# Two chunks of output rows multiplied side by side in the first sweep of a graph network kernel

## The chip, the core and the metric

One core of one Trainium2 chip. The metric is device time in microseconds (us). TensorE (PE, with its weight loads PEld) multiplies, VectorE (DVE) and ScalarE (ACT) work elementwise, GpSimd (POOL) and SyncE (SP) issue transfers here.

## The reference

```python
h = jnp.maximum(_layernorm(x, axis=-1), 0.0)
x = x + h @ W_self.T + (adj @ h) @ W_neigh.T + b
h = jnp.maximum(_layernorm(x, axis=-1), 0.0)
g = jax.nn.relu(adj @ (h @ W1) + b1)
g = jax.nn.relu(adj @ (g @ W2) + b2)
x = x + g
```

x is 8192x128 and adj 8192x8192, both float32. The time lies in three products of adj with an 8192x128 matrix, here called three sweeps (0, 1, 2).

## The kernel before, in words

**Tiling.** adj is cut into 8x8 blocks of 1024x1024. A block is named (i, j): i is the chunk of 1024 output rows, j the chunk of 1024 rows of the right-hand matrix (h, "the rows of x"). It comes as four tiles of 1 MB, each two slabs of 128x1024. To keep float32 accuracy each slab is split in two: ACT copies it to a rounded `a_high` (L429), DVE subtracts to get `a_rest` (L581). The rows are split the same way, once per half block (at slabs 0 and 4), into `g_high` (L435) and `g_rest` (L585). PE then does three products per slab, high x high, rest x high and high x rest, of two 512-column halves each: 6 matmuls (L800) into `lead_acc`, `side_acc` or `work_ps`.

**Order.** `plan()` (L51) lists the chunks: 0 to 7 are sweep 0, 8 to 15 sweep 1 (rows in reverse), 16 to 23 sweep 2. A block of kind SHARED is loaded and split once and multiplied twice: with h of this sweep into `lead_acc`, and with h of the next into `side_acc`. LEAD_ONLY blocks go to `lead_acc` alone. Chunk 0 has eight LEAD_ONLY blocks. Chunk 1 has three LEAD_ONLY blocks, (1, 0) as SHARED, and four more LEAD_ONLY ones. Chunk 2 has eight blocks of which (2, 0) and (2, 1) are SHARED.

**Rings.** Four slabs of `a_high` and `a_rest` (DEPTH = 4): ACT may split slab n only after PE has used slab n - 4 (`slab_used`). Four 1 MB tiles: SP reloads a tile after DVE has split its second slab (`rest_ready`). All engines run their instructions in order; what else they do is hung between the slabs by `steps_after`, one per engine (L458 ACT, L637 DVE, L808 PE).

**Steps named below.** In chunk 0: `x_stats` and `variance` (bn_stats L525, bn_aggr L534, DVE) of a coming chunk of x; `deviation` (ACT, square root); `row_shift` (DVE); `norm_x` (ACT, L391, eight slabs), which makes h of the next block; `turn` (PE transposes of h, L745), `save_turned` (ACT, L406), `self_term` (PE, h times W_self, L752), `save_self` (ACT, L410). When a chunk's products are done: `save_sum` (ACT, L417), `apply_weights` (PE, 16 matmuls, L752), `first_output` (DVE, L574), which makes x of the second layer, then `x1_stats`, `variance`, `deviation`, `row_shift`, `norm_x1`. `base_plus_x` and the bias (DVE, L563, L567) prepare what `first_output` adds. In chunk 1 the first output of chunk 0 gets x and bias added after it (L665, L567).

```python
for u in range(SLABS):
    pe.wait_ge(rest_ready, blk.n * SLABS + (u + 1))
    for g, acc, opens in accs:
        for w, a in ((g_high, a_high), (g_high, a_rest), (g_rest, a_high)):
```

Of the kernel before, what the change touches and what calls it, by code (L numbers as in the profile page):

```python
# [50 lines left out]
def plan():  # L51


    chunks = []
    for i in range(CHUNKS):
        lead, side = (i, 0, i, 1, LEAD_ONLY), (i, 0, 0, 1, SHARED)
        if i == 0:
            runs = [(CHUNKS, [lead])]
        elif i <= 2:

            first = 3 if i == 1 else 1
            rest = CHUNKS // 2 + first + 1
            runs = [(first, [lead]), (1, [side]), (rest - i - first, [(i, 0, i + first, 1, LEAD_ONLY)]),
                    (i - 1, [(i, 0, 1, 1, SHARED)]), (CHUNKS - rest, [(i, 0, rest, 1, LEAD_ONLY)])]
# [38 lines left out]
def straight_blocks(c):  # L103


    return CHUNKS if c == 0 else 2 if c < 2 * CHUNKS else 1
# [15 lines left out]
UNITS = 2 * CHUNKS + 1  # L122

# [11 lines left out]
def build(nc, adj_t, x_rows, consts, out_rows):  # L135
# [10 lines left out]
    def ends_with_extra(c):  # L146
        return chunks[c][2][-1][1][-1][-1] == EXTRA

    lead_ends = starts[1:]
    lead_ends[CHUNKS - 1] -= LATE  # L150
# [20 lines left out]
    with ExitStack() as ctx:  # L171
# [63 lines left out]
        first_x1_has_x = sem("first_x1_has_x")  # L235
# [3 lines left out]
        first_x1_ready = sem("first_x1_ready")  # L239
# [45 lines left out]

        def splits_g(c):
            return c <= 2 * CHUNKS
# [56 lines left out]
        def _(pool):  # L344
# [12 lines left out]
            for i in range(CHUNKS):  # L357
                pool.wait_ge(applied_saved, i + 1)
                if i == 0:
                    pool.wait_ge(first_x1_ready, 1)  # L360
                pool.dma_start(x1_dram[i], x_buf[:, i % 2]).then_inc(x1_stored[i % 2], 16)
# [18 lines left out]
        def _(act):  # L380
# [38 lines left out]
            def split_block(blk):  # L419
                a, b = places(blk, chunks[blk.chunk][0])  # L420
                for u in range(SLABS):
                    if u % PER_TILE == 0:
                        if blk.chunk == EARLY:
                            act.wait_ge(early_loaded[u // PER_TILE], 16)
                        else:
                            act.wait_ge(tile_loaded[u // PER_TILE], blk.n * 16 + (16 if blk.chunk < EARLY else 0))
                    if blk.chunk > 0 or blk.slab > 0 or u >= DEPTH:
                        act.wait_ge(slab_used, blk.n * SLABS + (u + 1 - DEPTH))
                    nc.scalar.activation(a_high[:, u % DEPTH], slab_of(blk, u), ACT.Copy).then_inc(high_ready, 1)  # L429
                    if u % HALF == 0 and splits_g(blk.chunk):  # L430
# [27 lines left out]
            def steps_after(c, slab):  # L458
                if c == 0:
                    b, u = slab // SLABS, slab % SLABS  # L460
                    if b == 0:
                        if u == 1:
                            norm_x(1, 0, HALF_CHUNK[1])
                        if u == 2:
                            deviation(2, range(SLABS))
                        if u >= 4:
                            norm_x(2, 1, range(2 * u - 8, 2 * u - 6))
                    elif b + 1 < CHUNKS:
                        if u == 1:
# [3 lines left out]
                    if u == 4 and b >= 1:  # L473
                        save_self(b - 1)
                    if u == 7:
                        save_turned(b)
                elif c < CHUNKS:
                    if slab == 3:
                        save_sum(c - 1)
                    if c == 1:  # L480
                        if slab == 4:
                            save_self(CHUNKS - 1)
                        if slab == 17:
                            deviation(ln1_unit(0), range(SLABS))
                        if 19 <= slab <= 22:
                            norm_x1(0, range(2 * slab - 38, 2 * slab - 36))
# [33 lines left out]
        def _(dve):  # L520
# [28 lines left out]
            def x1_stats(c, slabs):  # L549
                if c:  # L550
                    dve.wait_ge(applied_saved, c + 1)
                else:
                    dve.wait_ge(first_x1_ready, 1)
# [12 lines left out]
            def plus_bias(rows, sweep):  # L566
                return nc.vector.tensor_tensor(by_slab(rows), by_slab(rows), bias_rows(sweep), ALU.add)  # L567
# [9 lines left out]
            def split_block(blk):  # L577
                a, b = places(blk, chunks[blk.chunk][0])
                for u in range(SLABS):
# [3 lines left out]
                    if u % HALF == 0 and splits_g(blk.chunk):  # L583
                        dve.wait_ge(g_high_ready, blk.n * 2 + (u // HALF + 1))
# [11 lines left out]
            def finish_sum(c, some=slice(0, R)):  # L596
# [4 lines left out]
                if sweep == 1 and i == 0:  # L601
# [35 lines left out]
            def steps_after(c, slab):  # L637
                if c == 0:
                    b, u = slab // SLABS, slab % SLABS
                    if b == 0:  # L640
                        if u == 0:
                            row_shift(1, HALF_CHUNK[1])
                        if u == 1:
                            x_stats(1, range(SLABS))
                            variance(2, range(SLABS))
                        if u == 3:
                            row_shift(2, range(SLABS))
                        if u >= 4:
                            x_stats(2, range(2 * u - 8, 2 * u - 6))
                        if u == 7:  # L650
                            variance(3, range(SLABS))
                    else:
                        if u == 2 and b + 1 < CHUNKS:
                            row_shift(ln_unit(b + 1), range(SLABS))
                        if b + 2 < CHUNKS:
                            x_stats(b + 2, range(u, u + 1))
                            if u == 7:
                                variance(ln_unit(b + 2), range(SLABS))
                elif c < CHUNKS:
                    if c == 1:  # L660
                        if slab == 7:
                            first_output(0)
                        if slab == 9:
                            dve.wait_ge(applied_saved, 1)
                            nc.vector.tensor_tensor(x_buf[:, 0], x_buf[:, 0], x_raw[:, chunk_cols(0)], ALU.add  # L665
                                                    ).then_inc(first_x1_has_x, 1)
                        if slab == 11:
                            dve.wait_ge(first_x1_has_x, 1)
                            plus_bias(x_buf[:, 0], 0).then_inc(first_x1_ready, 1)
                        if slab == 13:  # L670
                            x1_stats(0, HALF_CHUNK[0])
                        if slab == 15:
                            x1_stats(0, HALF_CHUNK[1])
                            variance(ln1_unit(0), range(SLABS))
                        if slab == 18:
                            row_shift(ln1_unit(0), range(SLABS))
                        if slab == 26:
                            base_plus_x(1)
                        if slab == 28:
                            dve.wait_ge(base_has_x, 1)  # L680
                            plus_bias(base[:, chunk_cols(1)], 0).then_inc(base_ready, 2)
                    else:
# [9 lines left out]
                        if slab == 14:  # L692
                            dve.wait_ge(base_has_x, c)
                            plus_bias(base[:, chunk_cols(c)], 0).then_inc(base_ready, 1)
# [28 lines left out]
            for c in range(len(chunks)):  # L723
                if c == 1:
                    dve.wait_ge(consts_loaded, 16)
# [13 lines left out]
        def _(pe):  # L739
# [22 lines left out]
            def apply_weights(c):  # L762
                pe.wait_ge(sum_ready, c + 1)
                if c:
                    pe.wait_ge(applied_saved, c)
                if extras_before[c + 1]:
# [3 lines left out]
            def product_block(blk):  # L770
# [5 lines left out]
                if blk.kind == LEAD_ONLY:  # L776
# [31 lines left out]
            def steps_after(c, slab):  # L808
                if c == 0:
                    b, u = slab // SLABS, slab % SLABS  # L810
                    if u == 2:
                        turn(b)
                    if u == 7:
                        self_term(b)
                elif c < CHUNKS:
# [10 lines left out]
            for c in range(len(chunks)):  # L826
                if c == 1:
                    pe.wait_ge(turned_saved, CHUNKS)
# [34 lines left out]
```

## Time and profile before

| what | before |
|---|---|
| median of 3 runs | 2209.52 us (2209.31 to 2209.58) |
| profiled execution: time, span | 2209.47 us, 2207.7 us |
| PE busy | 2172.8 us, 98% of the span |
| DVE, ACT busy | 1665.9 us (75%), 1419.1 us (64%) |
| splits of slabs (L429, L581) | 1104 each |
| splits of rows (L435, L585) | 262 each |
| TensorE clock granted | 1.0 of full speed (2.4 GHz) in nearly all slices |
| moved by DMA | 596.10 MB, 270 GB/s over the span |

Busy time of PE includes matmuls that wait for their operands, so the kernel is read here by when matmuls start: the distance between the starts of two blocks, against that of a block in which nothing waits. Times of rows count from the start of the span. Of the 1104 slabs eight are split out of another buffer late in the kernel (1096 + 8).

### The profile page before, as it was taken

Reading aid. Unit: us, or ns where it says so; the run is one execution under the profiler, and the core shown is the slowest. Engines: PE = TensorE matmul, PEld = TensorE weight load, DVE = VectorE, ACT = ScalarE, POOL = GpSimd, SP = SyncE. Lnnn points to the kernel's source line nnn. Section 1 sums busy time; section 2 is a strip of 40 time slices with the busy share of each in tenths; the row PEclk is TensorE's granted clock in tenths of the full one; section 3 lists DMA queues with packets and bytes.
Section 4 is the critical chain, followed back from the end, with each engine's and each line's share of the span. In section 5 each row is a group of like instructions: output and inputs, shape, how many; then the busy total and the mean of one; then the engine's idle time right before and its main releaser. Section 6 shows DMA issues by size and latency. Waiting matters only on the chain.

```text
span 2207.7 us, 27659 instructions
## 1 busy us (share of the span) xinstructions
PE 2172.8 (98%) x9792; PEld 1790.8 (81%) x9792; DVE 1665.9 (75%) x1750; ACT 1419.1 (64%) x1559; POOL 18.4 (1%) x40
## 2 busy tenths in 40 slices
PE   7999999999999999999999999999999999999999
PEld 5777888888888888888788888888888888888887
DVE  7888878787676665775886868686777768677698
ACT  8977767676565564564765656565565656556575
POOL 0000000000000000000000000000000000000000
PEclk9999999999999999999999999999999999999999
DMA  8887888776666565665876767676777767778795
GB/s 333 301 303 297 318 305 312 266 290 254 265 261 240 204 250 196 228 261 202 295 287 239 289 242 289 240 294 235 273 269 262 267 236 293 264 289 304 288 354 205
DMA packets 84256, 596.10 MB, mean 270 GB/s; under 512 B 9360, under 2 KB 9360, under 8 KB 13520
## 3 DMA queue, kind: packets, MB, share of 16 engines
q1 hardware_dynamic: 79488, 575.70, 70.3%
q0 software_dynamic: 4688, 19.34, 2.4%
q8 instruction: 49, 0.80, 0.1%
q14 instruction: 31, 0.25, 0.0%
HBM read 586.61 MB, written 8.39 MB: 270 GB/s over the span
## 4 chain that ended last, share of the span: by engine, by line
PE 87%; DVE 6%; ACT 4%; issue 2%; DMA 1%; SPq 0%; DVEq 0%; ACTq 0%
PE lead_acc L800 45%; PE side_acc L800 26%; PE work_ps L800 13%; DVE a_rest L581 3%; ACT a_high L429 2%; PE work_ps L752 2%; ACT h_all L391 1%; DVE g_rest L585 1%; DMA a_ring<-in_adj_t 1%; DVE stats L525 1%; DVE x_buf L574 0%; DVE mean_var L534 0%; ACT h_all L410 0%; PE side_acc L752 0%; ACT g_high L435 0%
## 5 line engine op out<-in xcount | busy, mean ns | idle before, releaser
L581 DVE TENSOR_TENSOR a_rest<-a_ring,a_high 128x1024 fp32r<-128x1024 f32 x1096 | 1316.3, 1221 | 516.8 <-ACT a_high L429 505.9
L429 ACT ACTIVATE a_high<-a_ring 128x1024 fp32r<-128x1024 f32 x1096 | 1150.6, 1057 | 717.1 <-PE side_acc L800 599.6
L800 PE MATMUL lead_acc<-a_high,g_high 128*128 128x512 f32 x1744 | 546.7, 395 | 27.0 <-DVE g_rest L585 20.5
L800 PE MATMUL lead_acc<-a_rest,g_high 128*128 128x512 f32 x1744 | 538.5, 390 | 0.0
L800 PE MATMUL lead_acc<-a_high,g_rest 128*128 128x512 f32 x1744 | 538.1, 390 | 0.0
L800 PEld LDWEIGHTS lead_acc<-a_high,g_high 128*128 128x128 f32 x1744 | 321.6, 188 | 107.6 <-issue 21.3
L800 PEld LDWEIGHTS lead_acc<-a_rest,g_high 128*128 128x128 f32 x1744 | 327.9, 188 | 69.1
L800 PEld LDWEIGHTS lead_acc<-a_high,g_rest 128*128 128x128 f32 x1744 | 327.9, 188 | 69.0
L800 PE MATMUL side_acc<-a_high,g_high 128*128 128x512 f32 x896 | 276.8, 390 | 2.7 <-DVE a_rest L581 1.7
L800 PE MATMUL side_acc<-a_rest,g_high 128*128 128x512 f32 x896 | 276.0, 389 | 0.0
L800 PE MATMUL side_acc<-a_high,g_rest 128*128 128x512 f32 x896 | 275.9, 389 | 0.0
L585 DVE TENSOR_TENSOR g_rest<-h_all,g_high 128x512 fp32r<-128x512 f32 (+1 forms) x262 | 236.9, 904 | 0.0
L435 ACT ACTIVATE g_high<-h_all 128x512 fp32r<-128x512 f32 (+3 forms) x262 | 207.4, 792 | 0.0
L800 PEld LDWEIGHTS side_acc<-a_high,g_high 128*128 128x128 f32 x896 | 167.5, 188 | 39.9 <-DVE a_rest L581 3.9
L800 PEld LDWEIGHTS side_acc<-a_rest,g_high 128*128 128x128 f32 x896 | 168.2, 188 | 35.1
L800 PEld LDWEIGHTS side_acc<-a_high,g_rest 128*128 128x128 f32 x896 | 168.2, 188 | 35.1
L800 PE MATMUL work_ps<-a_high,g_high 128*128 128x512 f32 x432 | 133.7, 391 | 0.0
L800 PE MATMUL work_ps<-a_rest,g_high 128*128 128x512 f32 x432 | 133.1, 389 | 0.0
L800 PE MATMUL work_ps<-a_high,g_rest 128*128 128x512 f32 x432 | 133.0, 389 | 0.0
L800 PEld LDWEIGHTS work_ps<-a_high,g_high 128*128 128x128 f32 x432 | 80.6, 188 | 18.0 <-DVE g_rest L585 1.6
L800 PEld LDWEIGHTS work_ps<-a_rest,g_high 128*128 128x128 f32 x432 | 81.1, 188 | 17.0
L800 PEld LDWEIGHTS work_ps<-a_high,g_rest 128*128 128x128 f32 x432 | 81.1, 188 | 16.9
(50 smaller groups left out, 443.1 us busy)
## 6 DMA issues: line engine op xcount, KB each, us to landing
a_ring<-in_adj_t SPq DMA_DIRECT2D x548, 1024.0 KB, 4.9
x_rows<-x_buf POOLq DMA_DIRECT2D x8, 512.0 KB, 5.3
h_all<-in_adj_t POOLq DMA_DIRECT2D x4, 1024.0 KB, 5.8
part<-in_x_rows POOLq DMA_DIRECT2D x7, 512.0 KB, 6.4
out_rows<-o_buf POOLq DMA_DIRECT2D x7, 512.0 KB, 4.5
h_all<-x_rows POOLq DMA_DIRECT2D x6, 512.0 KB, 3.6
part<-in_x_rows SPq DMA_DIRECT2D x2, 256.0 KB, 3.1
out_rows<-o_buf SPq DMA_DIRECT2D x2, 256.0 KB, 2.0
```

The lines of the kernel that those rows point to most:

```text
L391: a = nc.scalar.activation(out[:, slab_cols(s)], rows[:, slab_cols(s)], ACT.Relu, bias=shift[:, s:s + 1], scale=inv[:, s:s + 1])
L429: nc.scalar.activation(a_high[:, u % DEPTH], slab_of(blk, u), ACT.Copy).then_inc(high_ready, 1)
L435: nc.scalar.activation(g_high[:, a:b, u:u + HALF].rearrange("p g s f -> p g (s f)"), h_all[:, a:b, bass.ds(blk.j * R + u * F, HALF * F)], ...
L525: bn = nc.vector.bn_stats(stats[:, s], rows[:, slab_cols(s)])
L581: rest = nc.vector.tensor_tensor(a_rest[:, u % DEPTH], slab_of(blk, u), a_high[:, u % DEPTH].bitcast(F32), ALU.subtract)
L585: rest = nc.vector.tensor_tensor(g_rest[:, a:b, u:u + HALF].rearrange("p g s f -> p g (s f)"), h_all[:, a:b, bass.ds(blk.j * R + u * F, HA ...
L752: mm = nc.tensor.matmul(out[:, slab_cols(s)], turned_rows[:, s * P:(s + 1) * P], w, start=True, stop=True)
L800: mm = nc.tensor.matmul(acc[:, cols(half)], w[:, g, u], a[:, u % DEPTH, cols(half)], start=opens and u == 0 and (w, a) == (g_high, a_high) ...
```

## The change

Chunks 0 and 1 become one chunk of 16 blocks: (0, j) and (1, j) follow each other for j = 0 to 7, into the two halves of `lead_acc`. The rows of x are split for the first of the two only. Chunk 1 is empty. Block (1, 0) is no longer SHARED, so it is loaded again in sweep 1, as a second LEAD_ONLY block of chunk 14. The steps of chunk 0 are spread over the 16 slabs of a pair of blocks; norm_x goes one slab at a time. base_plus_x and the bias of chunks 0 and 1 move into the pairs, so that the first output needs no x and bias after it. What follows the end of chunk 0 and of chunk 1 now stands near or in chunk 2.

```diff
         if i == 0:
-            runs = [(CHUNKS, [lead])]
-        elif i <= 2:
...
+            runs = [(CHUNKS, [(0, 0, 0, 1, LEAD_ONLY), (1, 0, 0, 1, LEAD_ONLY)])]
+        elif i == 1:
+            runs = []
+        elif i == 2:
+            runs = [(2, [lead]), (1, [side]), (2, [(i, 0, i + 2, 1, LEAD_ONLY)]),
+                    (1, [(i, 0, 1, 1, SHARED)]), (2, [(i, 0, i + 4, 1, LEAD_ONLY)])]
...
-        runs = [(1, [(i, 0, i, 1, LEAD_ONLY)]),
+        runs = [(2 if i == 1 else 1, [(i, 0, i, -1, LEAD_ONLY)]),
...
+def splits_rows(blk):
+    return blk.chunk <= 2 * CHUNKS and not (blk.chunk == 0 and blk.rows == 1)
...
+STATS_AT = {1: 0, 2: 1, 3: 2, 5: 3, 6: 4, 7: 5, 9: 6, 10: 7}
+NORM_AT = {5: 0, 6: 1, 8: 2, 9: 3, 10: 4, 11: 5, 12: 6, 13: 7}
+PAIR = 2 * SLABS
...
+    lead_ends[0] -= 1
...
             def steps_after(c, slab):
                 if c == 0:
-                    b, u = slab // SLABS, slab % SLABS
+                    b, u = slab // PAIR, slab % PAIR
...
-                        if u == 2:
+                        if u == 13:
                             deviation(2, range(SLABS))
-                        if u >= 4:
-                            norm_x(2, 1, range(2 * u - 8, 2 * u - 6))
+                        if u >= 14:
+                            norm_x(2, 1, HALF_CHUNK[u - 14])
...
-                        if 3 <= u <= 6:
-                            norm_x(ln_unit(b + 1), b + 1, range(2 * u - 6, 2 * u - 4))
+                        if u in NORM_AT:
+                            norm_x(ln_unit(b + 1), b + 1, range(NORM_AT[u], NORM_AT[u] + 1))
...
+                    if slab == SLABS * lead_ends[0] + 3:
+                        save_sum(0)
...
+                        if u == 13 and b in (3, 5):
+                            base_plus_x((b - 3) // 2)
+                        if u == 13 and b in (4, 6):
+                            add_base_bias((b - 4) // 2)
+                    if slab == PAIR * CHUNKS - 1:
+                        first_output(0)
...
+                if c == 0:
+                    accs = [(LEAD[0], lead_acc[:, blk.rows], blk.slab == SLABS * blk.rows)]
...
-                    if u == 7:
+                    if u == 10:
                         self_term(b)
+                    if slab == SLABS * lead_ends[0] + 3:
+                        apply_weights(0)
```

On ACT, in a block of chunk 0 before: from `deviation` on, the norm_x steps (`h_all<-part`) come in twos, the first right after the slab that follows `row_shift` on DVE.

```order
L383 ACTIVATE dev<-mean_var,eps_col 128x8
L429 ACTIVATE a_high<-a_ring 128x1024 x2
L391 ACTIVATE h_all<-part,shift,inv 128x128 x2
L429 ACTIVATE a_high<-a_ring 128x1024
L435 ACTIVATE g_high<-h_all 128x512
L391 ACTIVATE h_all<-part,shift,inv 128x128 x2
L410 ACTIVATE h_all<-side_acc 128x1024
L429 ACTIVATE a_high<-a_ring 128x1024
L391 ACTIVATE h_all<-part,shift,inv 128x128 x2
```

The same stretch of ACT in a pair of the change (line numbers are ten higher):

```order
L393 ACTIVATE dev<-mean_var,eps_col 128x8
L439 ACTIVATE a_high<-a_ring 128x1024 x3
L445 ACTIVATE g_high<-h_all 128x512
L439 ACTIVATE a_high<-a_ring 128x1024
L401 ACTIVATE h_all<-part,shift,inv 128x128
L439 ACTIVATE a_high<-a_ring 128x1024
L401 ACTIVATE h_all<-part,shift,inv 128x128
L439 ACTIVATE a_high<-a_ring 128x1024
L416 ACTIVATE o_buf<-work_ps 128x1024
```

The first norm now has four slabs between it and `deviation` instead of two, and one norm stands between two slabs instead of two; `save_self` (`h_all<-side_acc`) has moved to slab 14 of the pair.

On DVE, the end of chunk 0 and the first slabs of chunk 2 in the change (`x_buf<-work_ps` is first_output):

```order
L589 TENSOR_TENSOR x_buf<-work_ps,h_all 128x1024
L596 TENSOR_TENSOR a_rest<-a_ring,a_high 128x1024
L600 TENSOR_TENSOR g_rest<-h_all,g_high 128x512
L596 TENSOR_TENSOR a_rest<-a_ring,a_high 128x1024
L539 BN_STATS stats<-x_buf 128x6 x4
L596 TENSOR_TENSOR a_rest<-a_ring,a_high 128x1024
L539 BN_STATS stats<-x_buf 128x6 x4
L548 BN_AGGR mean_var<-stats 128x2 x8
...
L589 TENSOR_TENSOR x_buf<-work_ps,h_all 128x1024
L596 TENSOR_TENSOR a_rest<-a_ring,a_high 128x1024
L539 BN_STATS stats<-x_buf 128x6 x4
L596 TENSOR_TENSOR a_rest<-a_ring,a_high 128x1024
```

Both first outputs and both sets of statistics of the second layer stand within the 13 slabs from the last of chunk 0 to slab 11 of chunk 2; before, those of chunk 0 stood in chunk 1 and those of chunk 1 in chunk 2.

## Rows read from the trace of the kernel before

**Rows 1.** Timeline of PE: start us, length us, engine, line, out<-in, count.
```profile
12.95 1.19 PE L800 MATMUL lead_acc<-a_high,g_high 128*128 128x512 f32 x2 [12.95 <-DVE g_rest L585]
...
134.59 0.71 PE L800 MATMUL lead_acc<-a_high,g_high 128*128 128x512 f32 x2
...
230.40 0.62 PE L800 MATMUL lead_acc<-a_high,g_high 128*128 128x512 f32 x2
...
241.28 0.62 PE L800 MATMUL lead_acc<-a_high,g_high 128*128 128x512 f32 x2
...
353.73 0.62 PE L800 MATMUL lead_acc<-a_high,g_high 128*128 128x512 f32 x2
```

**Rows 2.** Timeline of PE: third slab, turn, self_term, and a block with apply_weights.
```profile
18.20 0.73 PE L800 MATMUL lead_acc<-a_high,g_high 128*128 128x512 f32 x2
...
19.69 1.03 PE L745 MATMUL work_ps<-identity,h_all 128*128 128x128 f32 x8
20.48 0.71 PE L800 MATMUL lead_acc<-a_high,g_high 128*128 128x512 f32 x2
...
27.41 1.95 PE L752 MATMUL side_acc<-consts_sb,o_buf 128*128 128x128 f32 x16
...
2088.01 0.62 PE L800 MATMUL lead_acc<-a_high,g_high 128*128 128x512 f32 x2
...
2100.69 0.62 PE L800 MATMUL lead_acc<-a_high,g_high 128*128 128x512 f32 x2
```

**Rows 3.** Timeline of ACT in block 3 of chunk 0.
```profile
62.64 0.88 ACT L391 ACTIVATE h_all<-part,shift,inv 128x128 f32<-128x128 f32 x2 [1.44 <-DVE shift L545]
63.42 1.05 ACT L429 ACTIVATE a_high<-a_ring 128x1024 fp32r<-128x1024 f32 x1
64.38 0.61 ACT L435 ACTIVATE g_high<-h_all 128x512 fp32r<-128x512 f32 x1
64.89 0.86 ACT L391 ACTIVATE h_all<-part,shift,inv 128x128 f32<-128x128 f32 x2
65.66 1.01 ACT L410 ACTIVATE h_all<-side_acc 128x1024 f32<-128x1024 f32 x1
66.57 1.05 ACT L429 ACTIVATE a_high<-a_ring 128x1024 fp32r<-128x1024 f32 x1
```

**Rows 4.** Timeline of DVE in the same block: row_shift, and the last statistics with variance.
```profile
62.21 0.19 DVE L543 RECIPROCAL inv<-dev 128x8 f32<-128x8 f32 x1
...
62.52 0.28 DVE L525 BATCH_NORM_STATS2 stats<-part 128x6 f32<-128x128 f32 x1
...
72.22 0.29 DVE L525 BATCH_NORM_STATS2 stats<-part 128x6 f32<-128x128 f32 x1
...
73.10 1.20 DVE L581 TENSOR_TENSOR a_rest<-a_ring,a_high 128x1024 fp32r<-128x1024 f32 x1
```

**Rows 5.** Timeline of DVE in chunk 1, where DVE never waits.
```profile
154.05 0.68 DVE L585 TENSOR_TENSOR g_rest<-h_all,g_high 128x512 fp32r<-128x512 f32 x1
154.65 1.22 DVE L581 TENSOR_TENSOR a_rest<-a_ring,a_high 128x1024 fp32r<-128x1024 f32 x1
155.78 0.86 DVE L525 BATCH_NORM_STATS2 stats<-x_buf 128x6 f32<-128x128 f32 x4
156.57 2.34 DVE L581 TENSOR_TENSOR a_rest<-a_ring,a_high 128x1024 fp32r<-128x1024 f32 x2
```

**Rows 6.** Timeline of PE in chunk 1: a matmul that waited, and the next.
```profile
162.13 0.73 PE L800 MATMUL lead_acc<-a_high,g_high 128*128 128x512 f32 x2 [1.29 <-DVE g_rest L585]
162.71 0.62 PE L800 MATMUL lead_acc<-a_rest,g_high 128*128 128x512 f32 x2
```

**Rows 7.** Timeline of ACT: the first slab copied after the block start at 230.40.
```profile
230.60 1.06 ACT L429 ACTIVATE a_high<-a_ring 128x1024 fp32r<-128x1024 f32 x1 [0.30 <-PE lead_acc L800]
```

**Rows 8.** Windows: length, busy us of five engines, PEclk, DMA share, GB/s.
```profile
29.15:134.60 105.45, 100.93 (x507) 79.92 (x506) 89.43 (x164) 95.63 (x140) 1.58 (x3) 1.00 0.82 303
...
219.50:230.40 10.90, 10.90 (x49) 9.01 (x48) 10.63 (x11) 9.32 (x10) 0.00 (x0) 1.00 0.99 387
```

**Rows 9.** Waits of ACT in sweep 0 (13 to 360): us, times, longest.
```profile
ACT a_high L429 <- DMA a_ring<-in_adj_t: 1.1, 1, 1.1
```

More of the change, by code:

```diff
@@ L57, in plan @@
         if i == 0:
-            runs = [(CHUNKS, [lead])]
-        elif i <= 2:
[L61 to L64, printed above, removed]
+            runs = [(CHUNKS, [(0, 0, 0, 1, LEAD_ONLY), (1, 0, 0, 1, LEAD_ONLY)])]
[4 more added lines that the diff above has]
+                    (1, [(i, 0, 1, 1, SHARED)]), (2, [(i, 0, i + 4, 1, LEAD_ONLY)])]
         elif i == CHUNKS - 1:
@@ L122, with rows_split @@
 UNITS = 2 * CHUNKS + 1
+def splits_rows(blk):
+    return blk.chunk <= 2 * CHUNKS and not (blk.chunk == 0 and blk.rows == 1)
+def rows_split(blk):
+    return blk.n // 2 if blk.chunk == 0 else blk.n + -CHUNKS
+STATS_AT = {1: 0, 2: 1, 3: 2, 5: 3, 6: 4, 7: 5, 9: 6, 10: 7}
+NORM_AT = {5: 0, 6: 1, 8: 2, 9: 3, 10: 4, 11: 5, 12: 6, 13: 7}
+PAIR = 2 * SLABS
 def g_count(sweep, j, kind):
@@ L146, in ends_with_extra @@
     def ends_with_extra(c):
-        return chunks[c][2][-1][1][-1][-1] == EXTRA
+        return c != 1 and chunks[c][2][-1][1][-1][-1] == EXTRA
     lead_ends = starts[1:]
+    lead_ends[0] -= 1
     lead_ends[CHUNKS - 1] -= LATE
@@ L429, in split_block @@
                     nc.scalar.activation(a_high[:, u % DEPTH], slab_of(blk, u), ACT.Copy).then_inc(high_ready, 1)
-                    if u % HALF == 0 and splits_g(blk.chunk):
+                    if u % HALF == 0 and splits_rows(blk):
                         if blk.chunk == 0 and blk.slab == 0:
@@ L470, in steps_after @@
                             deviation(ln_unit(b + 1), range(SLABS))
-                        if 3 <= u <= 6:
-                            norm_x(ln_unit(b + 1), b + 1, range(2 * u - 6, 2 * u - 4))
-                    if u == 4 and b >= 1:
-                        save_self(b - 1)
+                        if u in NORM_AT:
+                            norm_x(ln_unit(b + 1), b + 1, range(NORM_AT[u], NORM_AT[u] + 1))
                     if u == 7:
                         save_turned(b)
+                    if u == 14:
+                        save_self(b)
+                    if slab == SLABS * lead_ends[0] + 3:
+                        save_sum(0)
                 elif c < CHUNKS:
@@ L479, in steps_after @@
                         save_sum(c - 1)
[L480 to L483, printed above, removed]
+                    if c == 2:
+                        if slab == 5:
                             deviation(ln1_unit(0), range(SLABS))
-                        if 19 <= slab <= 22:
-                            norm_x1(0, range(2 * slab - 38, 2 * slab - 36))
+                        if 7 <= slab <= 14:
+                            norm_x1(0, range(slab - 7, slab - 6))
+                        if slab == 16:
+                            deviation(ln1_unit(1), range(SLABS))
+                        if 18 <= slab <= 21:
+                            norm_x1(1, range(2 * slab - 36, 2 * slab - 34))
                     else:
@@ L549, in x1_stats @@
             def x1_stats(c, slabs):
[L550 to L553, printed above, removed]
+                dve.wait_ge(applied_saved, c + 1)
                 slab_stats(ln1_unit(c), x_buf[:, c % 2], slabs)
@@ L564, in base_plus_x, with add_base_bias @@
                                         ).then_inc(base_has_x, 1)
-            def plus_bias(rows, sweep):
-                return nc.vector.tensor_tensor(by_slab(rows), by_slab(rows), bias_rows(sweep), ALU.add)
+            def add_base_bias(i):
+                dve.wait_ge(base_has_x, i + 1)
+                if i == 0:
+                    dve.wait_ge(consts_loaded, 16)
+                rows = by_slab(base[:, chunk_cols(i)])
+                nc.vector.tensor_tensor(rows, rows, bias_rows(0), ALU.add).then_inc(base_ready, 1)
             def first_output(c):
@@ L582, in split_block @@
                                                    a_high[:, u % DEPTH].bitcast(F32), ALU.subtract)
-                    if u % HALF == 0 and splits_g(blk.chunk):
-                        dve.wait_ge(g_high_ready, blk.n * 2 + (u // HALF + 1))
+                    if u % HALF == 0 and splits_rows(blk):
+                        dve.wait_ge(g_high_ready, rows_split(blk) * 2 + (u // HALF + 1))
                         rest = nc.vector.tensor_tensor(
@@ L600, in finish_sum @@
                 acc = lead_acc[:, c % 2, some]
-                if sweep == 1 and i == 0:
+                if sweep == 1 and i <= 1:
                     nc.vector.tensor_copy(s_buf[:, some], acc).then_inc(sum_ready, 1)
@@ L638, in steps_after @@
                 if c == 0:
-                    b, u = slab // SLABS, slab % SLABS
+                    b, u = slab // PAIR, slab % PAIR
                     if b == 0:
@@ L642, in steps_after @@
                             row_shift(1, HALF_CHUNK[1])
-                        if u == 1:
-                            x_stats(1, range(SLABS))
+                        if 4 <= u <= 11:
+                            x_stats(1, range(u - 4, u - 3))
+                        if u == 11:
                             variance(2, range(SLABS))
-                        if u == 3:
+                        if u == 13:
                             row_shift(2, range(SLABS))
-                        if u >= 4:
-                            x_stats(2, range(2 * u - 8, 2 * u - 6))
-                        if u == 7:
+                        if u >= 12:
+                            x_stats(2, range(2 * u - 24, 2 * u - 22))
+                        if u == 15:
                             variance(3, range(SLABS))
@@ L654, in steps_after @@
                             row_shift(ln_unit(b + 1), range(SLABS))
-                        if b + 2 < CHUNKS:
-                            x_stats(b + 2, range(u, u + 1))
-                            if u == 7:
+                        if u in STATS_AT and b + 2 < CHUNKS:
+                            x_stats(b + 2, range(STATS_AT[u], STATS_AT[u] + 1))
+                            if u == 10:
                                 variance(ln_unit(b + 2), range(SLABS))
-                elif c < CHUNKS:
[L660 to L670, printed above, removed]
+                        if u == 13 and b in (3, 5):
+                            base_plus_x((b - 3) // 2)
@@ L671, in steps_after @@
+                        if u == 13 and b in (4, 6):
+                            add_base_bias((b - 4) // 2)
+                    if slab == PAIR * CHUNKS - 1:
+                        first_output(0)
+                elif c < CHUNKS:
+                    if c == 2:
+                        if slab == 1:
                             x1_stats(0, HALF_CHUNK[0])
-                        if slab == 15:
+                        if slab == 2:
                             x1_stats(0, HALF_CHUNK[1])
                             variance(ln1_unit(0), range(SLABS))
-                        if slab == 18:
+                        if slab == 6:
@@ L676, in steps_after @@
                             row_shift(ln1_unit(0), range(SLABS))
[L677 to L681, printed above, removed]
+                        if slab == 9:
+                            first_output(1)
+                        if slab == 10:
+                            x1_stats(1, HALF_CHUNK[0])
@@ L682, in steps_after @@
+                        if slab == 11:
+                            x1_stats(1, HALF_CHUNK[1])
+                            variance(ln1_unit(1), range(SLABS))
+                        if slab == 17:
+                            row_shift(ln1_unit(1), range(SLABS))
+                        if slab == 19:
+                            base_plus_x(2)
+                        if slab == 21:
+                            add_base_bias(2)
                     else:
@@ L765, in apply_weights @@
                     pe.wait_ge(applied_saved, c)
+                else:
+                    pe.wait_ge(turned_saved, CHUNKS)
                 if extras_before[c + 1]:
@@ L775, in product_block @@
                 opens_side = blk.kind == SHARED and blk.slab is not None and blk.slab == first_shared[c]
-                if blk.kind == LEAD_ONLY:
+                if c == 0:
+                    accs = [(LEAD[0], lead_acc[:, blk.rows], blk.slab == SLABS * blk.rows)]
+                elif blk.kind == LEAD_ONLY:
                     accs = [(LEAD[sweep], lead_acc[:, c % 2], opens_lead)]
@@ L809, in steps_after @@
                 if c == 0:
-                    b, u = slab // SLABS, slab % SLABS
+                    b, u = slab // PAIR, slab % PAIR
                     if u == 2:
                         turn(b)
-                    if u == 7:
+                    if u == 10:
                         self_term(b)
+                    if slab == SLABS * lead_ends[0] + 3:
+                        apply_weights(0)
                 elif c < CHUNKS:
```

15 lines of the change are left out of this document (2 added, 13 removed).

## The prediction

> **What bounds the kernel now.** The busy shares say PE, but a busy matmul may be a waiting one, so I read the timeline of PE first, by starts. In [rows 1] a block in which nothing waits takes 241.28 - 230.40 = 10.88 us, that is 1.36 per slab. A block with one apply_weights takes 2100.69 - 2088.01 = 12.68 [rows 2], so 16 small matmuls cost 1.80; self_term is the same 16 [rows 2], and I price it the same. A turn costs 20.48 - 19.69 = 0.79 [rows 2]. The first two slabs take 18.20 - 12.95 = 5.25 instead of 2.72 [rows 1, 2]: 2.53 more, which the change leaves alone.
>
> With these prices sweep 0 can be held against its floor. Chunk 0 ran from 12.95 to 134.59 [rows 1], 121.64; its floor is 8 x 10.88 + 8 x 0.79 + 8 x 1.80 + 2.53 = 110.29, so PE waited 11.35. Chunk 1 took 106.69; its floor is 9 products (one block is multiplied twice) x 10.88 + 1.80 = 99.72: 6.97 waited. Chunk 2 took 353.73 - 241.28 = 112.45 against 10 x 10.88 + 1.80 = 110.60: 1.85. Together 20.17 us of waiting up to 353.73. That is all the change can win; PE's work stays the same 192 block products, 8 turns, 8 self_terms and 24 apply_weights.
>
> Why PE waits in chunk 0: per block PE needs 10.88 + 0.79 + 1.80 = 13.47. By starts, ACT spends 0.96 on a slab, 0.51 on a row split, 0.77 on two norms, 0.91 on a copy out of PSUM [rows 3]; per block 8 x 0.96 + 2 x 0.51 + 4 x 0.77 + 2 x 0.91 = 13.6. DVE spends 1.13 on a slab, 0.60 on a row split, 0.79 on four statistics [rows 5], 0.88 on the last statistics with variance and 0.31 on row_shift [rows 4]; per block 8 x 1.13 + 1.20 + 1.58 + 0.9 + 0.31 = 13.0. All three are near the same length, and a hand-off breaks them: ACT idles 1.44 for row_shift [rows 3] and then has a slab and two norms, 1.73, for each 1.36 of PE. In chunk 1 DVE is late: it runs without a gap [rows 5] while PE waits 1.29 for it [rows 6].
>
> **The change, part by part.**
>
> *Pairs.* Two blocks now share turn, self_term, norms, statistics and row splits. PE needs 21.76 + 0.79 + 1.80 = 24.35 per pair. ACT needs 16 x 0.96 + 1.02 + 8 x 0.39 + 1.82 + 0.3 = 21.6. DVE needs 16 x 1.13 + 1.20 + 1.58 + 0.9 + 0.31 = 22.1, and 23.2 in the four pairs that hold base_plus_x or its bias (a 128x1024 step, priced as a slab, 1.13). So PE is the longest by 1.1 to 2.7. Does a burst break it? ACT starts a slab 0.20 after the block start that frees its buffer [rows 1, 7], copies 1.06, DVE subtracts 1.22 [rows 5]: 2.5, with hand-offs about 2.6, and PE wants it three slabs, 4.08, after the release. The slack is about 1.5 us, 0.9 where a row split follows. In pairs 1 to 7 a slab with its norm costs ACT 1.35 against 1.36, the norms begin three slabs after row_shift, and no slab carries over 1.2 of extra work on DVE apart from base_plus_x at slab 13, after self_term has given 1.80. I take 0 for them. Bounds: 0, and what a block waits now, 11.35 / 8 = 1.4, in every block.
>
> *Pair 0* has the statistics of two chunks. From PE's start of slab 10, DVE ends slab 11 and variance at about 1.2, slabs 12 and 13 with two statistics each at 3.9, row_shift at 4.2. Then ACT: four norms 1.55, save_self 0.91, a slab 0.96, four norms 1.55, slab 16 0.96, to 10.1; DVE's slab and row split add 1.73: 11.9. PE wants slab 16 at 6 x 1.36 + 1.80 = 9.96. It waits 2.0 over slabs 15 and 16, and every wait costs 0.13 more in the restart (0.58 from 162.13 to 162.71, against 0.45) [rows 6]: 2.3. Bounds 0 and 4.6, twice that.
>
> *Chunk 2* inherits two tails. From the last slab of chunk 0 to slab 12, DVE must do 13 more slabs 14.7, four row splits 2.4, two first_outputs 2.3, four groups of four statistics 3.2, two variances 1.8, one row_shift 0.3: 24.7. PE spends 13 x 1.36 + 1.80 = 19.5 on that. The excess of 5.2 less the slack of 1.5 is 3.7 of waiting; about four restarts make it 4.2. The two SHARED blocks split twice the width of x, 0.6 more than a slack of 0.9 easily takes: 0.4 each. Sum 5.0 where 1.85 stood. Bounds: 0, and two tails at chunk 1's 6.97, 13.9; the sum is from this chunk's own list, so I keep 5.0.
>
> *Chunk 1 empty.* Its own waits, 6.97, go with it. The x and bias additions after first_output (two DVE steps in a row) go too; their like is in the pairs.
>
> *Block (1, 0) in sweep 1.* Not an added product: 10.88 leaves sweep 0 and comes back there as a LEAD_ONLY block. Added are 8 slab splits on ACT and DVE, one set of row splits and 4.2 MB of tiles. Over its eight slabs DVE has 8 x 1.13 + 1.2 + save_extra and bias, 2 x 1.13 = 12.5, against 12.68 on PE: 0 to 1, I take 0.5.
>
> *Transfers.* A pair moves 8 MiB of adj and up to 0.5 MiB of x, 8.91 MB, in 24.35 us: 366 GB/s. The trace already ran 387 GB/s over a whole block of 10.9 us with PE busy throughout [rows 8], and ACT waited for a tile once in sweep 0, 1.1 us [rows 9]. I take 0. The Trainium skill (DMA: Bandwidth & Descriptors, Where 436 GB/s comes from) says that for transfers between HBM and SBUF the HBM side, about 358 GB/s, binds. By that rule five pairs with x would take 8.91 / 0.358 = 24.9, 0.55 longer each, and the sum would be 2199.9; the row's 387 stands against it.
>
> **The sum.** Start of chunk 3: 12.95 + 2.53 + 26 x 10.88 + 6.32 + 14.40 + 3.60 = 322.68, plus waits 2.3 + 5.0 = 329.98. Against 353.73 that is 23.75 earlier; 10.88 and 0.5 come back in sweep 1: 12.4 saved. The profiled execution took 2209.47, within 0.05 of the median 2209.52. Forecast: **2197.1 us**.
>
> **The rivals.**
> 1. *The rings absorb everything.* No wait in pair 0, chunk 2 or sweep 1: 7.8 less, 2189.3. For it: 1.1 to 2.7 spare per pair. Against: chunk 1 now, where a shorter list already showed [rows 6].
> 2. *The wait for row_shift stays, once per pair.* The 11.35 of chunk 0 then stays as it is, in place of the 2.3 of pair 0: 9.05 more, 2206.2, no change that can be told. For it: ACT still follows DVE in order. Against: three slabs of distance instead of one.
> 3. *It stays in every block: slower.* ACT and DVE hand over at every slab, and if each of the 16 blocks loses the 1.4 us it loses now, chunk 0 waits 22.7, 20.4 more than forecast: 2217.5. It decides from about 1.05 per block (16.8 over the forecast in all). For it: DVE at 23.2 of 24.35. Against: plain blocks run at 10.88 now, with DVE at 10.2 [rows 1, 5].
> 4. *Transfers bind.* Below 366 GB/s a pair with x is longer than PE's 24.35. Midway between the two rates of [rows 8], 303 and 387, is 345: 8.91 / 0.345 = 25.8, 1.5 more in each of the five pairs that load x, 2204.5. For it: the demand now lasts 200 us without a pause. Against: the 303 was demand, as the 387 of the other window shows. The rule of the Trainium skill named above is this rival with a milder price.
> 5. *The moved block is not hidden.* If the second LEAD_ONLY block waits like chunk 2's tail, some 2.4 beyond the 0.5, 2199.5: the change would then do less than it says, since the sharing it gives up is paid in sweep 1.
>
> **How the numbers follow.** Chances: forecast 0.75, rival 1 0.08, rival 2 0.07, rival 3 0.03, rival 4 0.03, rival 5 0.04. A measurement can tell about 0.2%, 4.4 us: faster is below 2205.1, slower above 2213.9. Faster takes the forecast and rivals 1, 4, 5: 0.90; same is rival 2: 0.07; slower is rival 3: 0.03. The range, 2190 to 2205, holds the forecast with rivals 4 and 5: 7 down is nearly all of the estimated waits gone, 8 up is chunk 2 at 13, near its bound. Rivals 1 to 3 lie outside, under 0.2.
>
> **What would show it.** In the changed profile: pairs 1 to 7 start 24.35 apart (the last one 1.80 more), the first about 29; chunk 2 starts near 214.4 and chunk 3 near 330; PE's waits in chunk 2 name DVE's splits near slabs 2 and 9 to 12; ACT does not wait for tiles; sweep 1 is 10.9 longer and chunk 14 shows no wait over 1. Pairs of over 25 us with idle ACT before norm_x mean rival 2 or 3, with ACT waiting for DMA rival 4. The prediction is wrong if chunk 3 starts after 337 or before 323.

## Result and profile after

| what | before | after |
|---|---|---|
| median | 2209.51 us (2209.31 to 2209.58, 4 runs) | 2196.03 us (2195.29 to 2196.72, 4 runs) |
| profiled span | 2207.7 us | 2194.1 us |
| PE, DVE, ACT busy | 2172.8, 1665.9, 1419.1 us | 2164.1, 1663.3, 1418.0 us |
| splits of slabs / of rows (each engine) | 1104 / 262 | 1112 / 248 |
| moved by DMA | 596.10 MB | 600.32 MB |

The ratio is 0.9939, 95% interval 0.9924 to 0.9954: faster by 13.5 us, where 12.4 was forecast. 2196.03 lies in the range of 2190 to 2205.

The timeline of PE after the change; these are the starts of blocks, to be held against [rows 1]. The first is the start of pair 0, then pairs 1, 2 and 3, chunk 2, its second and third block, and chunk 3:

```profile
13.68 1.19 PE L822 MATMUL lead_acc<-a_high,g_high 128*128 128x512 f32 x2 [13.68 <-DVE g_rest L600]
...
41.73 0.73 PE L822 MATMUL lead_acc<-a_high,g_high 128*128 128x512 f32 x2 [1.44 <-DVE g_rest L600]
...
66.35 0.39 PE L822 MATMUL lead_acc<-a_high,g_high 128*128 128x512 f32 x1
...
90.80 0.39 PE L822 MATMUL lead_acc<-a_high,g_high 128*128 128x512 f32 x1
...
214.97 0.39 PE L822 MATMUL lead_acc<-a_high,g_high 128*128 128x512 f32 x1
...
227.65 0.39 PE L822 MATMUL lead_acc<-a_high,g_high 128*128 128x512 f32 x1
...
241.76 0.47 PE L822 MATMUL lead_acc<-a_high,g_high 128*128 128x512 f32 x1
...
328.93 0.39 PE L822 MATMUL lead_acc<-a_high,g_high 128*128 128x512 f32 x1
```

Pair 2 lasts 24.45 us, the forecast sum of 24.35 and 0.10 more. Pair 0 lasts 28.05, and the second block of chunk 2 takes 241.76 - 227.65 = 14.11 where 10.88 is its floor. Chunk 3 starts at 328.93, 24.8 earlier than before [rows 1]; 11.6 come back in sweep 1 (the second LEAD_ONLY block of chunk 14, 10.88 and 0.68 of waiting).

ACT in pair 2, the counterpart of [rows 3]:

```profile
69.45 1.05 ACT L439 ACTIVATE a_high<-a_ring 128x1024 fp32r<-128x1024 f32 x1
70.40 0.48 ACT L401 ACTIVATE h_all<-part,shift,inv 128x128 f32<-128x128 f32 x1
70.78 1.04 ACT L439 ACTIVATE a_high<-a_ring 128x1024 fp32r<-128x1024 f32 x1
71.73 0.48 ACT L401 ACTIVATE h_all<-part,shift,inv 128x128 f32<-128x128 f32 x1
72.88 1.06 ACT L439 ACTIVATE a_high<-a_ring 128x1024 fp32r<-128x1024 f32 x1 [0.67 <-PE lead_acc L822]
```

The first norm no longer waits for row_shift. A slab with its norm takes 1.33 (69.45 to 70.78), under PE's 1.36, so ACT falls back to waiting for PE, which is where an engine off the critical path belongs.

ACT in the second half of pair 0:

```profile
29.10 2.01 ACT L439 ACTIVATE a_high<-a_ring 128x1024 fp32r<-128x1024 f32 x2 [0.81 <-DMA a_ring<-in_adj_t]
...
31.56 1.06 ACT L439 ACTIVATE a_high<-a_ring 128x1024 fp32r<-128x1024 f32 x1 [0.26 <-DMA a_ring<-in_adj_t]
33.81 1.65 ACT L401 ACTIVATE h_all<-part,shift,inv 128x128 f32<-128x128 f32 x4 [1.20 <-DVE shift L559]
```

Here ACT waits twice for a tile and then for row_shift, before the first of two bursts of four norms. In pairs 1 to 7 it waits for neither.

PE's waits in chunk 2, the counterpart of [rows 6]:

```profile
230.91 0.74 PE L822 MATMUL lead_acc<-a_high,g_high 128*128 128x512 f32 x2 [0.39 <-DVE a_rest L596]
...
232.82 0.73 PE L822 MATMUL lead_acc<-a_high,g_high 128*128 128x512 f32 x2 [0.26 <-DVE a_rest L596]
...
235.99 0.74 PE L822 MATMUL lead_acc<-a_high,g_high 128*128 128x512 f32 x2 [1.52 <-DVE g_rest L600]
```

They stand at slabs 10, 11 and 12, behind the second first_output, the two halves of its statistics and the row split, as forecast. The first block, where the forecast had a wait near slab 2, takes its floor (227.65 - 214.97 = 12.68).

### The profile page after: what moved, and what is told of

It is laid out like the page before. It is cut to its first block, busy times and chain, and to the rows that moved or that the text cites. A ratio compares the mean times of both kernels' runs of the same rounds, so it can differ in the third digit from the quotient of the medians.

```text
span 2194.1 us, 27224 instructions
## 1 busy us (share of the span) xinstructions
PE 2164.1 (99%) x9792; PEld 1792.2 (82%) x9792; DVE 1663.3 (76%) x1744; ACT 1418.0 (65%) x1552; POOL 18.4 (1%) x40
## 2 busy tenths in 40 slices
DMA packets 84834, 600.32 MB, mean 274 GB/s; under 512 B 9424, under 2 KB 9424, under 8 KB 13584
## 4 chain that ended last, share of the span: by engine, by line
PE 92%; DVE 5%; ACT 2%; issue 1%; DMA 1%; SPq 0%; DVEq 0%; ACTq 0%
PE lead_acc L822 50%; PE side_acc L822 26%; PE work_ps L822 13%; DVE a_rest L596 2%; PE work_ps L770 2%; ACT a_high L439 1%; DMA a_ring<-in_adj_t 1%; DVE g_rest L600 1%; DVE stats L539 1%; PE side_acc L770 1%; ACT h_all L401 0%; DVE x_buf L589 0%; PE work_ps L763 0%; DVE mean_var L548 0%; DVE o_buf L632 0%
## 5 line engine op out<-in xcount | busy, mean ns | idle before, releaser
L822 PEld LDWEIGHTS lead_acc<-a_high,g_high 128*128 128x128 f32 x1760 | 326.5, 188 | 94.4 <-issue 20.6
L822 PE MATMUL side_acc<-a_high,g_high 128*128 128x512 f32 x880 | 271.8, 390 | 2.7 <-DVE a_rest L596 1.7
L822 PE MATMUL side_acc<-a_rest,g_high 128*128 128x512 f32 x880 | 271.1, 389 | 0.0
L822 PE MATMUL side_acc<-a_high,g_rest 128*128 128x512 f32 x880 | 271.0, 389 | 0.0
L600 DVE TENSOR_TENSOR g_rest<-h_all,g_high 128x512 fp32r<-128x512 f32 (+1 forms) x248 | 226.4, 913 | 0.2 <-issue 0.2
L445 ACT ACTIVATE g_high<-h_all 128x512 fp32r<-128x512 f32 (+3 forms) x248 | 197.9, 798 | 0.0
```

Of the source, the lines that this page charges most:

```text
L445: nc.scalar.activation(g_high[:, a:b, u:u + HALF].rearrange("p g s f -> p g (s f)"), h_all[:, a:b, bass.ds(blk.j * R + u * F, HALF * F)], ...
L600: rest = nc.vector.tensor_tensor(g_rest[:, a:b, u:u + HALF].rearrange("p g s f -> p g (s f)"), h_all[:, a:b, bass.ds(blk.j * R + u * F, HA ...
L822: mm = nc.tensor.matmul(acc[:, cols(half)], w[:, g, u], a[:, u % DEPTH, cols(half)], start=opens and u == 0 and (w, a) == (g_high, a_high) ...
```

## Experiments

The theory behind the forecast: a wait arises where the work listed in a few slabs exceeds PE's time by more than the ring's slack of about 1.5 us, and a stretch is bound by PE when every engine's sum is below PE's. Two rivals for what made the gain: *placement* (spreading the norms would do it without side-by-side blocks) and *row splits* (splitting the rows once for two blocks). Waits of blocks and pairs in this section are their length, by starts, over the floor.

**Norms back in twos, in the changed kernel.** They also stand closer to row_shift again: from slab 3 on instead of 5, one slab behind it instead of three.

```diff
-                        if u in NORM_AT:
-                            norm_x(ln_unit(b + 1), b + 1, range(NORM_AT[u], NORM_AT[u] + 1))
+                        if 3 <= u <= 6:
+                            norm_x(ln_unit(b + 1), b + 1, range(2 * u - 6, 2 * u - 4))
```

> The changed kernel, with the norms of a pair put back in twos at slabs 3 to 6, right behind row_shift. Theory (sums per pair fit, and a wait comes only where the work listed in a few slabs exceeds PE's time by more than the ring's slack of about 1.5): ACT has 4 x 0.37 too much in these slabs, plus a row split 0.51 and save_turned 0.91, less the turn's 0.79: about 0.5 to 1 of waiting in each of pairs 1 to 6, 2199 to 2202. Rival 'placement' (spreading the norms made the gain): about 1.8 per pair again, 2207 to 2209. Rival 'row splits' (splitting x once for two blocks made it): no change, 2196.

Measured: 2203.58 us, 7.5 more than the change. ACT in pair 2:

```profile
70.70 0.88 ACT L401 ACTIVATE h_all<-part,shift,inv 128x128 f32<-128x128 f32 x2 [0.65 <-DVE shift L559]
71.48 1.05 ACT L439 ACTIVATE a_high<-a_ring 128x1024 fp32r<-128x1024 f32 x1
72.44 0.61 ACT L445 ACTIVATE g_high<-h_all 128x512 fp32r<-128x512 f32 x1
72.95 0.86 ACT L401 ACTIVATE h_all<-part,shift,inv 128x128 f32<-128x128 f32 x2
73.72 1.05 ACT L439 ACTIVATE a_high<-a_ring 128x1024 fp32r<-128x1024 f32 x1
```

The wait for row_shift is back: 0.65 here, 0.46 to 1.12 in each of pairs 1 to 6, 4.6 together. A slab with two norms takes 1.72 on ACT. Pairs 2 to 6 wait 0.9 to 1.4 each, pair 1 waits 1.9; over pairs 1 to 6 this is 6.5 more than in the change. (The slow first matmuls, see the end, are 0.8 of the 7.5.) The time is above the theory's 2199 to 2202 and below the 2207 to 2209 of placement alone. The run does not separate the bursts from the shorter distance to row_shift.

**Rows split for both blocks.**

```diff
-    return blk.chunk <= 2 * CHUNKS and not (blk.chunk == 0 and blk.rows == 1)
+    return blk.chunk <= 2 * CHUNKS
...
-    return blk.n // 2 if blk.chunk == 0 else blk.n + -CHUNKS
+    return blk.n
```

> The changed kernel, with the rows of x split again for the second block of each pair (16 more row splits on ACT and on DVE). Theory: DVE 23.3 per pair, 24.4 in the four pairs with a base step, against 24.35 on PE: 0 in most pairs, 0 to 0.3 in four, 2196 to 2198. Rival 'row splits': their 1.2 us of DVE in each of eight pairs comes back as waiting, about 2205. Rival 'placement': no change.

Measured: 2198.04 us. In pairs 1 to 7 every block is as long as in the change, to 0.01; only pair 0, which is already late, waits 1.5 more at its end (3.48 for 2.02). The *row splits* rival falls: 1.2 us of DVE and 1.0 of ACT saved per pair lie beside PE, which is not waiting for either.

**The kernel before, norms spread.** row_shift and deviation move two slabs and one slab earlier.

```diff
-                        if u == 1:
+                        if u == 0:
                             deviation(ln_unit(b + 1), range(SLABS))
-                        if 3 <= u <= 6:
-                            norm_x(ln_unit(b + 1), b + 1, range(2 * u - 6, 2 * u - 4))
+                        if u in NORM_AT:
+                            norm_x(ln_unit(b + 1), b + 1, NORM_AT[u])
...
-                        if u == 2 and b + 1 < CHUNKS:
+                        if u == 0 and b + 1 < CHUNKS:
                             row_shift(ln_unit(b + 1), range(SLABS))
...
+NORM_AT = {2: range(0, 2), 3: range(2, 3), 4: range(3, 4), 5: range(4, 6), 6: range(6, 7), 7: range(7, 8)}
```

> The kernel before, with row_shift two slabs earlier and the norms of a block of chunk 0 spread over slabs 2 to 7 instead of 3 to 6. Theory: ACT's sum of a block, 13.6, is already as long as PE's 13.47, so a block still waits 0.3 to 1 instead of 1.8: 2203 to 2207. Rival 'placement': the waits of chunk 0 go almost wholly, 2200.

Measured: 2200.47 us, 9.1 less than before (ratio 0.9958, 0.9939 to 0.9978). Two block starts on PE, and ACT around the block between them:

```profile
58.22 0.48 PE L801 MATMUL lead_acc<-a_high,g_high 128*128 128x512 f32 x1
...
71.92 0.48 PE L801 MATMUL lead_acc<-a_high,g_high 128*128 128x512 f32 x1
```

```profile
57.45 1.05 ACT L430 ACTIVATE a_high<-a_ring 128x1024 fp32r<-128x1024 f32 x1
58.40 0.87 ACT L392 ACTIVATE h_all<-part,shift,inv 128x128 f32<-128x128 f32 x2
59.17 1.05 ACT L430 ACTIVATE a_high<-a_ring 128x1024 fp32r<-128x1024 f32 x1
...
70.21 2.00 ACT L430 ACTIVATE a_high<-a_ring 128x1024 fp32r<-128x1024 f32 x2
72.11 0.88 ACT L392 ACTIVATE h_all<-part,shift,inv 128x128 f32<-128x128 f32 x2
```

A block takes 13.70 instead of 15.26 (its mean over blocks 2 to 5 before). ACT runs this block without an idle row, from the slab at 57.45 to its like in the next block, the second of the two at 70.21. So the sum on ACT, forecast as 13.6 against PE's 13.47, is the floor, and the block meets it; the further 0.1 to 0.8 of hand-off that the theory added was not there. On this count *placement* was right: what the change won in chunk 0 needed no side-by-side blocks.

What in the placement did it can be read from ACT. In blocks 2 to 5 of the kernel before, ACT idles once per block, the 1.44 for row_shift [rows 3], and is busy for the rest; here it does not idle, and a block is 1.56 shorter. Over chunk 0 ACT's waits for row_shift fall from 8.9 to 0.7, while the blocks get 9.2 shorter together. So nearly all of the gain is that wait, which goes when the norms stand further behind row_shift. Two of the six steps here still hold two norms; the trace leaves about 0.1 per block for the bursts as such.

**Moving what is still late.** The second tail of chunk 2 went into the SHARED block (first_output at slab 16 instead of 9, the rest behind it), pair 0's statistics and norms were spread, and a third kernel added to both the head of chunks 3 to 7.

> The changed kernel, with the second tail of chunk 2 (first_output of chunk 1, its statistics, deviation, norms, base_plus_x, bias) moved from slabs 9 to 21 into the SHARED block of slabs 16 to 24, where PE takes 2.72 per slab. Theory: the 3.2 us that PE waits in the second block of chunk 2 fall to under 0.5: 2193. If waiting only moves to the next block: 2196.

Measured: 2194.55 us. The second block of chunk 2 waits 1.00 instead of 3.23; the theory had under 0.5. What remains is probably the first tail, though no run shows it: ACT still idles 0.56 for row_shift at slab 7, and then has a norm in each of eight slabs and two row splits. The whole gains 1.5 where the block gains 2.2, since a later first start and more slow matmuls behind it cost 0.9 in this profile.

```diff
-                        if u == 13:
+                        if u == 6:
                             deviation(2, range(SLABS))
-                        if u >= 14:
-                            norm_x(2, 1, HALF_CHUNK[u - 14])
+                        if 8 <= u:
+                            norm_x(2, 1, range(u - 8, u - 7))
...
-                        if 4 <= u <= 11:
-                            x_stats(1, range(u - 4, u - 3))
-                        if u == 11:
+                        if 1 <= u <= 4:
+                            x_stats(1, range(2 * u - 2, 2 * u))
+                        if u == 5:
                             variance(2, range(SLABS))
-                        if u == 13:
+                        if u == 7:
                             row_shift(2, range(SLABS))
...
```

> The changed kernel, with the statistics of chunk 1 of x in pair 0 three to seven slabs earlier (slabs 1 to 4, two at a time), its row_shift at slab 7 and its norms one per slab from 8 on, instead of two bursts of four at slabs 14 and 15. Theory: the 2.0 us that PE waits at the end of pair 0 go, 2194. Rival: that wait comes from the tiles, for which ACT waited 0.8 and 0.3 in pair 0: it stays, 2196.

Measured: 2195.10 us. The second block of pair 0 takes its floor: its wait of 2.02 is gone. ACT does not wait for a tile in that block either, so this run alone does not refute the rival; the first run does. Its pair 0 has the change's bursts and late row_shift, ACT waits for no tile in the second block, and the block waits 2.03 all the same. So the wait came from the late row_shift and the bursts of norms behind it, which this run moves together, and not from tiles. Pair 1 starts only 1.1 earlier than in the change's profile, since the first block has more of the slow first matmuls (2.91 over its floor for 1.68).

```diff
...
-                        if slab == 7:
+                        if slab == 8:
                             first_output(c - 1)
-                        if slab == 8:
+                        if slab == 9:
                             x1_stats(c - 1, range(SLABS))
```

> The second tail of chunk 2 moved as in the run before this pair, pair 0 spread as in the other, and in chunks 3 to 7 first_output and the statistics one slab later, into the SHARED second block (slabs 8 and 9 instead of 7 and 8). Theory: 2.8 from chunk 2, 1.8 from pair 0, and 1.3 in each of five chunks, 6.4: together 11, 2185. If the rings' slack is not what decides, the heads of chunks 3 to 7 stay at 1.3 each: 2191.

Measured: 2186.61 us, ratio to before 0.9898 (0.9880 to 0.9915): better than both kernels, and 9.4 under the change. The start of chunk 3, of its second block, which is SHARED, and of that block's second half (slab 4):

```profile
325.16 0.39 PE L822 MATMUL lead_acc<-a_high,g_high 128*128 128x512 f32 x1
...
337.84 0.39 PE L822 MATMUL lead_acc<-a_high,g_high 128*128 128x512 f32 x1
...
348.73 0.39 PE L822 MATMUL lead_acc<-a_high,g_high 128*128 128x512 f32 x1
```

The last two in the change, where chunk 3 starts at 328.93:

```profile
342.23 0.47 PE L822 MATMUL lead_acc<-a_high,g_high 128*128 128x512 f32 x1 [0.46 <-DVE g_rest L600]
...
353.77 0.39 PE L822 MATMUL lead_acc<-a_high,g_high 128*128 128x512 f32 x1
```

12.68 and 10.89: the first block and the half of the second at their floor, where the change has 13.30 and 11.54. Two DVE steps moved by one slab each, into a block in which PE takes 2.72 per slab, are worth 1.3 us in each of five chunks.

**Placement alone.** The spread norms of the third run, and the head moved by one slab in chunks 2 to 7, in the kernel before.

> The kernel before, with the norms of chunk 0 spread (as in the third run) and first_output with its statistics one slab later in chunks 2 to 7 (as in the sixth): placement alone, without side-by-side blocks. Theory: 9.0 for chunk 0 and 1.3 in each of six chunks, 7.8: 2192.7. What is left against the sixth run, some 6 us, is what the side-by-side order itself brings, mostly chunk 1's 6.9 of waiting. If the two edits get in each other's way: 2196 or more.

Measured: 2193.02 us (ratio 0.9927, 0.9910 to 0.9943). The two edits add up. This kernel, without any side-by-side block, has a median 3 us under the change's, though the intervals of the two ratios overlap; the sixth run is 6.4 under it, mostly chunk 1's waits, 6.9, which only the new order removes here. No run moved the steps of chunk 1 in the kernel before, so whether placement could have removed these waits too is not shown.

**Transfers.** Extra loads of 0.5 MB, always of the same rows of x, into an unused buffer, one and two per pair, in pairs 0 to 4.

```diff
...
+                if i >= 3:
+                    for q in range(2):
+                        pool.wait_ge(extra_loaded, 16 * ((i - 3) * 2 + q))
+                        pool.dma_start(extra[:], x_rows[0]).then_inc(extra_loaded, 16)
```

> The changed kernel, with one more load of 0.5 MB of x into an unused buffer in each of pairs 0 to 4: 9.44 MB in 24.35 us, 387 GB/s. Theory (transfers have room, 387 was seen): 2196, pairs 24.35 apart. Rival 'transfers bind near 366': 1.4 per pair, 2203.

> The same with two more loads in each of pairs 0 to 4: 9.96 MB, 409 GB/s in 24.35 us. Theory: above what was seen; if about 390 is the limit, 25.5 per pair, 1.2 in each of five: 2202. If pairs stay 24.35 apart, the limit lies above 409. Rival 'transfers bind near 366': 2.9 per pair, 2210.

Measured: 2199.11 and 2198.55 us, both above the 2196 of the theory for one load. Windows in the kernel with two loads (length, busy of five engines, PEclk, DMA share, GB/s), cut where the change's pairs 2, 3 and 4 begin, 1.5 us before this kernel's:

```profile
66.40:90.80 24.40, 24.40 (x122) 20.58 (x121) 22.43 (x38) 21.97 (x30) 1.57 (x3) 1.00 1.00 404
90.80:115.30 24.50, 24.50 (x122) 20.65 (x121) 23.46 (x39) 22.15 (x30) 1.57 (x3) 1.00 1.01 410
115.30:139.70 24.40, 24.40 (x121) 20.60 (x120) 23.45 (x38) 22.12 (x30) 0.53 (x1) 1.00 1.01 401
```

From pair to pair by this kernel's own starts (67.90, 92.36, 116.84, 141.29) the rates are 404, 409 and 398 GB/s, and pairs 2 to 4 keep the length of the change's own to 0.01. Of the 2.5 to 3.1 us that these kernels lose, 1.6 to 1.9 stand before pair 1: the slow first matmuls, and a wait at the end of pair 0 of 2.9 for 2.0, the cause of which is not shown. With two loads another 0.9 is lost in chunks 14 and 15, long after the loads. With one load a tile comes late in pair 4, and the block waits 0.7:

```profile
121.05 1.06 ACT L445 ACTIVATE a_high<-a_ring 128x1024 fp32r<-128x1024 f32 x1 [2.58 <-DMA a_ring<-in_adj_t]
```

So neither 366 nor 390 is a limit on the rate, though a single tile can still be late. The HBM-side figure of about 358 GB/s in the Trainium skill (DMA: Bandwidth & Descriptors, Where 436 GB/s comes from) does not bind this one core.

## Why the prediction was right

*The floor.* The blocks that wait for nothing take 10.88 and 12.68 in every profile, the pairs of the change 24.35 and 0.1; the total of 20.17 us of waiting, read from starts alone, set the scale.

*Pairs 1 to 7* were taken as 0 and waited 1.0 in all. *Pair 0* was taken as 2.3 and waited 2.0, at slabs 15 and 16 and for the reason given. *Start and slow slabs* gave 13.68 + 1.68 for 12.95 + 2.53. *The block moved to sweep 1* waited 0.68 for 0.5, at the row split before its neighbour. *Transfers* at 0 held for PE. The sign that ACT does not wait for tiles held in pairs 1 to 7; in pair 0 it waited 0.81 and 0.26.

*Chunk 2* is the term that was mis-sized: "Sum 5.0" against 3.36. The two SHARED blocks cost 0.13 for the 0.8 given: they wait once, at the first split. The rest, 4.2, measured 3.23: the first tail made PE wait for nothing near slab 2. Its list is also 0.4 too long, since the 0.9 of a variance holds a statistic that the groups of four count already [rows 4]. Start of chunk 3: 329.98 forecast, 328.93 measured. There is some luck in so close a hit: the pairs cost 1.0 more and chunk 2 1.6 less than forecast.

*What the working did not say* is which part of the change wins. It said that PE waits in chunk 0 because three sums are near one another and a hand-off breaks them, and gave the gain to the pairs. Four kernels tell the two apart:

| | norms in twos, close behind row_shift | norms spread, further behind row_shift |
|---|---|---|
| one block at a time | 2209.5 | 2200.5 |
| side by side | 2203.6 | 2196.0 |

The placement gives 9.0 or 7.6, the side-by-side order 5.9 or 4.5. Alone they would add up to 14.9, together they give 13.5; the difference is hardly more than what the slow first matmuls vary by. In both kernels of the left column ACT waits for row_shift in nearly every block or pair (8.9 us in all, and 4.6 in pairs 1 to 6), in the right column only before the first matmul and in pair 0 (1.20). So the columns differ by this wait at least as much as by the bursts. The shared row splits, the plainest saving in the diff, give nothing in pairs 1 to 7.

*The rivals.* The wait for row_shift (rivals 2 and 3) is not in the change, but the first run, with the norms one slab behind row_shift, brings it back at 0.46 to 1.12 in pairs 1 to 6. So the mechanism of rival 2 was real, and the three slabs of distance, which the prediction held against it, are what kept it out. Rival 1's full absorption is nearly what the sixth run reaches by moving the steps: 2186.6, further down than 2189.3, because it also takes the waits at the heads of chunks 3 to 7, which the forecast left alone.

*Still open:* the slab at which the first tail of chunk 2 would stop waiting (1.0 left), and the 4.8 us that PE waits in the last block of chunk 7, in every kernel here; neither was tried. Bursts without the wait for row_shift, or the wait without bursts, were not run either.

## What to carry to other kernels

Price a step between two pieces of a pipeline by the slack of the ring there, not by the engine's average load: the same norms cost 9 us close behind row_shift and in twos, and almost none with row_shift earlier and the norms spread, with ACT at 64 to 65% of the span either way. Look first for the step that makes an engine stand idle for another one's result, and put it earlier. Before reordering work, move the odd steps, also into the stretches where the bound engine takes longest per piece; here that gave more than the new order, and the two nearly add. Fewer instructions on an engine that is not late (the 14 row splits) are worth nothing by themselves.

## What was unexpected

The first matmuls start about 0.43 us apart instead of 0.227, though the granted clock of that stretch is listed as 1.00, and how long that lasts differs between profiles: until about 16.8 us in the change, 18.6 before, 19.4 in the third run; the first start itself lies between 12.95 and 14.27. Together this moves the whole kernel by over a microsecond from profile to profile, and the times of the kernel before alone spread from 2208.4 to 2210.4. So the gains of 1 to 1.5 us above (the fourth and fifth run) rest on the lengths of blocks and not on the medians. And one core held about 404 GB/s from HBM for 73 us (pairs 2 to 4 with two extra loads), at a DMA share of 1.0, without one PE block growing longer.
